# One stacked bias product for each expert output, and a gate product whose weights stay in the array

### Which function is being tuned?

```python
def _L0_ffn_ref(hidden_states, gate_w, w1, b1, w2, b2, sw1, sb1, sw2, sb2):      # 8 experts of 128, top 2, and a shared one of 512
    xf = x.reshape(-1, x.shape[-1])
    scores = softmax(xf @ gate_w.T, axis=-1)
    topk_w, topk_i = top_k(scores, 2)
    topk_w = topk_w / (topk_w.sum(-1, keepdims=True) + 1e-20)
    combine = zeros((T, 8)).at[arange(T)[:, None], topk_i].add(topk_w)
    h1 = relu(einsum('th,ehf->tef', xf, w1) + b1)
    eo = einsum('tef,efh->teh', h1, w2) + b2
    y = einsum('te,teh->th', combine, eo)
    shared = relu(xf @ sw1 + sb1) @ sw2 + sb2
    return y + shared

def _L1_ffn_ref(x, attn_w, attn_b, gate_w, gate_b, w1, b1, w2, b2):              # two experts are chosen once, for all nodes
    aw = softmax(x @ attn_w + attn_b, axis=1)
    pooled = sum(x * aw, axis=1)
    gates = softmax(pooled @ gate_w + gate_b, axis=-1)
    g = gates masked to its top 2, divided by its sum
    h = gelu(einsum('bsd,edh->ebsh', x, w1) + b1)
    eo = gelu(einsum('ebsh,eho->ebso', h, w2) + b2)
    return einsum('ebso,be->bso', eo, g)
```

### Which lines change?

The gate product is turned round: the 8 columns of gate weights are now the stationary operand and 250 nodes move; ScalarE copies the 8x250 result to SBUF, and two small transposes bring it back to nodes by rows. The product stands in the middle of the first output pass, the transposes behind that pass. The bias products of the first expert layer become one of 73 rows, for which VectorE writes the combining weights once more to rows 64 to 71, and the rest of the biases is copied to the same rows once. In the last layer value and rest of the biases lie in rows 0 and 32 of one array, with zeros between, and one product of 33 rows takes both.

```diff
-        self.vb = sb.weights("vb", [40, D])
+        self.vb = sb.weights("vb", [73, D])
...
-                                  ([(vb[0:EX + 1, :], b2_rows), (vb[32:32 + EX, :], b2_rows[0:EX, :])], *(a[:] for a in self.vb))]
+                                  ([(vb[0:EX + 1, :], b2_rows), (vb[32:32 + EX, :], b2_rows[0:EX, :]), (vb[64:65 + EX, :], b2_rows)], *(a[:] for a in self.vb))]
...
+        if t == 3:
+            dve.wait_ge(self.w.s_lo, 2)
+            dve.tensor_copy(self.vb[0][64:73, :], self.vb[1][64:73, :].bitcast(F32)).then_inc(self.s_vb, 1)
...
-        cw = sb("cw", [40, 2, P], F32R)
+        cw = sb("cw", [73, 2, P], F32R)
+        gt = sb("gt", [EX, 2 * P], F32)
...
-                for h in range(2):
-                    ins = product(pe, banks[:P, 5, EX * h:EX * (h + 1)], xt.parts(), vg, half_of(h), range(KT))
-                ins.then_inc(s_g, 1)
+                product(pe, banks[0:EX, 5, 0:2 * P], vg, xt.parts(),
+                        lambda w, x, c: (w[:, c, :], x[:, c, :, :].rearrange("p h n -> p (h n)")), range(KT)).then_inc(s_g, 1)
+
+            def gate_back(i):
+                pe.wait_ge(s_gt, i + 1)
+                for h in range(2):
+                    ins = pe.transpose(banks[:P, 5, EX * h:EX * (h + 1)], gt[:, h * P:(h + 1) * P], ident[:EX, :EX])
+                ins.then_inc(s_gb, 1)
...
                 pe.matmul(out, cw[:, h, :], vb[0][:, :], start=True, stop=False)
-                pe.matmul(out, cw[0:EX + 1, h, :], vb[1][0:EX + 1, :], start=False, stop=False)
                 for q, f in enumerate(order):
+                    if h == 0 and q == FT // 2 and i + 1 < NP:
+                        gate(i + 1)
...
                 for q in range(FT):
-                    if i == 0 and q == 3:
+                    if i == 0 and q == 1:
+                        gate_back(0)
+                    if i == 0 and q == 4:
                         chosen(0)
                     hidden(i, q)
...
                 output(i, 0)
                 if i + 1 < NP:
-                    gate(i + 1)
+                    gate_back(i + 1)
                 output(i, 1)
...
+            def gate_out(i):
+                act.wait_ge(s_g, i + 1)
+                if i:
+                    act.wait_ge(s_gb, i)
+                act.copy(gt[:, :], banks[0:EX, 5, 0:2 * P]).then_inc(s_gt, 1)
...
+                dve.tensor_copy(cw[64:64 + EX, :, :], tr)
                 dve.tensor_copy(cw[0:EX, :, :], tr).then_inc(s_c1, 1)
...
-                    if i == 0 and q == 1:
+                    if i == 0 and q == 2:
                         combining(0)
...
-        vb = last.weights("vb", [1, TOP, D])
+        vb = [last(f"vb{a}", [parts, TOP, D], dt) for a, (parts, dt) in enumerate(((33, F32R), (1, F32)))]
...
-        one_r = last("one_r", [1, P + 1], F32R)
+        one_r = last("one_r", [33, P + 1], F32R)
...
-                    for a in range(2):
-                        ins = pe.matmul(acc_o, one_r[:, 0:P], vb[a][:, j, :], start=False, stop=a == 1)
-                    ins.then_inc(s_o, 1)
+                    pe.matmul(acc_o, one_r[:, 0:P], vb[0][:, j, :], start=False, stop=True).then_inc(s_o, 1)
...
-            dve.wait_ge(s_u, NT)
-            dve.memset(one_r[:, :].bitcast(F32), 1.0).then_inc(s_one, 1)
...
+            dve.wait_ge(s_u, NT)
+            dve.memset(one_r[:, :].bitcast(F32), 1.0)
+            dve.memset(vb[0][:, :, :].bitcast(F32), 0.0).then_inc(s_one, 1)
+            dve.wait_ge(s_one, 1)
             hidden(0)
```

More of the change, by code:

```diff
@@ L1581, in __init__ @@
         self.s_zero = k.sem("s_moe_zero")
+        self.s_vb = k.sem("s_moe_vb")
         self.s_small = k.sem("s_moe_small")
@@ L1653, in experts_phase @@
         g0 = sb("g0", [P, 8, 2], F32)
-        cw = sb("cw", [40, 2, P], F32R)
+        cw = sb("cw", [73, 2, P], F32R)
+        gt = sb("gt", [EX, 2 * P], F32)
         stats = PairStats(k, sb, "st2", x, mean, rstd, again)
         s_c0, s_g, s_gs, s_ge = sem("c0"), sem("g"), sem("gs"), sem("ge")
+        s_gt, s_gb = sem("gt"), sem("gb")
         s_ct, s_c1, s_cc = sem("ct"), sem("c1"), sem("cc")
@@ L1673, in _ @@
             pool.wait_ge(s_c0, 2)
-            pool.memset(cw[0:EX + 1, :, :].bitcast(F32), 1.0).then_inc(s_c0, 1)
+            pool.memset(cw[0:EX + 1, :, :].bitcast(F32), 1.0)
+            pool.memset(cw[64:65 + EX, :, :].bitcast(F32), 1.0).then_inc(s_c0, 1)
             pool.wait_ge(s_c0, 3)
@@ L1694, in chosen @@
                 for h in range(2):
-                    ins = pe.transpose(banks[0:EX, 5, 128 + h * P:128 + (h + 1) * P], g1[:, 7, h, :], ident[:P, :P])
+                    ins = pe.transpose(banks[0:EX, 5, 256 + h * P:256 + (h + 1) * P], g1[:, 7, h, :], ident[:P, :P])
                 ins.then_inc(s_ct, 1)
@@ L1713, in hidden @@
                 if f < EX:
-                    ins = pe.matmul(bank[:, 2 * P:4 * P], sel_r[:, f, :], cw[:, :, :].rearrange("p h n -> p (h n)"),
+                    ins = pe.matmul(bank[:, 2 * P:4 * P], sel_r[:, f, :], cw[0:40, :, :].rearrange("p h n -> p (h n)"),
                                     start=True, stop=True)
@@ L1721, in output @@
                 out = banks[:P, 6 + h, :]
+                if i == 0 and h == 0:
+                    pe.wait_ge(early.s_vb, 1)
                 pe.matmul(out, cw[:, h, :], vb[0][:, :], start=True, stop=False)
-                pe.matmul(out, cw[0:EX + 1, h, :], vb[1][0:EX + 1, :], start=False, stop=False)
                 for q, f in enumerate(order):
+                    if h == 0 and q == FT // 2 and i + 1 < NP:
+                        gate(i + 1)
                     if i == 0 and h == 0 and q % 2 == 0:
@@ L1751, in weights_exp @@
                 act.activation(g1[:, 1], g1[:, 0], ACT.Exp).then_inc(s_ge, 1)
+            gate_out(0)
             weights_exp(0)
@@ L1782, in _ @@
                     xt.high(act, i + 1, s_h, FT * i + FT)
+                    gate_out(i + 1)
                     weights_exp(i + 1)
@@ L1801, in choose @@
                 many = iota8[:, :].unsqueeze(1).to_broadcast([P, 2, EX])
-                dve.wait_ge(s_g, i + 1)
+                dve.wait_ge(s_gb, i + 1)
                 if i:
@@ L1831, in combining @@
                     dve.wait_ge(s_h, FT * i)
-                tr = banks[0:EX, 5, 128:128 + 2 * P].rearrange("p (h n) -> p h n", n=P)
+                tr = banks[0:EX, 5, 256:256 + 2 * P].rearrange("p (h n) -> p h n", n=P)
+                dve.tensor_copy(cw[64:64 + EX, :, :], tr)
                 dve.tensor_copy(cw[0:EX, :, :], tr).then_inc(s_c1, 1)
@@ L2072, in piece @@
         def piece(n, a):
-            return v2[a][:, n * HT:(n + 1) * HT, :] if n < TOP else vb[a][:, :, :]
+            if n == TOP:
+                return (vb[0][0:1, :, :], vb[0][32:33, :, :], vb[1][:, :, :])[a]
+            return v2[a][:, n * HT:(n + 1) * HT, :]
         def hidden_weights(a, f):
@@ L2110, in _ @@
                 sp.dma_start(piece(j, 2), w2[ds(e, 1)].rearrange("a (c p) f -> p (a c) f", p=128)).then_inc(s_vin[j], 16)
-                sp.dma_start(vb[2][:, j, :], b2[ds(e, 1), :]).then_inc(s_vin[TOP], 16)
+                sp.dma_start(vb[1][:, j, :], b2[ds(e, 1), :]).then_inc(s_vin[TOP], 16)
             for t in range(NT):
@@ L2399, in _ @@
                 act.wait_ge(s_vin[n], 16 * TOP if n == TOP else 16)
+                if n == TOP:
+                    act.wait_ge(s_one, 1)
                 act.copy(piece(n, 0), piece(n, 2)).then_inc(s_vh, 1)
```

### What did one profiled run look like?

How to read it: one execution, slowest core, us unless ns; L and a number is a source line. 1 busy time by engine, 2 the same in 40 slices (tenths; PEclk the granted TensorE clock), 3 DMA queues, 4 the chain that set the end, 5 groups by cost and what they waited for, 6 DMA issues and landing times. The chain is left out here.

```text
span 1503.2 us, 29184 instructions
## 1 busy us (share of the span) xinstructions
PE 1376.5 (92%) x10530; PEld 1008.3 (67%) x10530; DVE 923.1 (61%) x2219; ACT 588.0 (39%) x900; POOL 101.3 (7%) x95
## 2 busy tenths in 40 slices
PE   4899998999989999989999799999599999999598
PEld 1455455555567666658888788888388877777475
DVE  6866556676647787766649544343376683567743
ACT  1111111111169999965433422232054433344452
POOL 0000000000010000006330520000000003000000
PEclk9999999999999999999999899999799999999699
DMA  8977778878640000001013100000300302113101
GB/s 249 313 265 233 227 246 253 275 259 276 217 119 31 2 2 2 3 30 49 1 35 138 56 1 1 1 1 1 90 1 1 96 19 73 41 31 112 29 28 41
DMA packets 90370, 144.67 MB, mean 96 GB/s; under 512 B 21786, under 2 KB 26394, under 8 KB 90250
## 3 DMA queue, kind: packets, MB, share of 16 engines
q1 hardware_dynamic: 85094, 130.95, 26.9%
q10 hardware_dynamic: 5156, 12.08, 2.6%
HBM read 134.76 MB, written 8.24 MB: 95 GB/s over the span
## 5 line engine op out<-in xcount | busy, mean ns | idle before, releaser
L386 PE MATMUL banks<-raw,oh_d 128*64 128x512 f32 (+1 forms) x720 | 194.0, 614 | 31.4 <-DMA raw<-in_edge_attr_dram 31.3
L300 DVE TENSOR_SCALAR oh_s<-iota_s,src_f 128x1250 bf16<-128x1250 f16 x360 | 195.7, 544 | 0.6 <-issue 0.6
L298 DVE TENSOR_SCALAR oh_d<-iota_s,dst_f 128x64 f32<-128x64 f16 x360 | 90.4, 251 | 106.6 <-PE banks L386 75.1
L381 PEld LDWEIGHTS banks<-oh_s,oh_d 128*64 128x64 bf16 (+1 forms) x1080 | 67.0, 113 | 126.2 <-issue 111.1
L381 PE MATMUL banks<-oh_s,oh_d 128*64 128x418 bf16 (+1 forms) x1080 | 133.2, 352 | 12.4 <-DVE oh_s L300 12.4
L1071 DVE SCALAR_TENSOR_TENSOR er<-er,counts 125x500 f32<-125x500 f32 x160 | 101.1, 675 | 40.8 <-ACT er L1058 39.3
L1045 ACT ACTIVATE er<-banks,five 125x1000 f32<-125x1000 f32 x100 | 109.1, 1091 | 21.8 <-PE banks L991 19.5
L1058 ACT ACTIVATE er<-er,five 125x1000 f32<-125x1000 f32 x100 | 112.3, 1124 | 0.0
L1004 PE MATMUL banks<-er,vs 125*32 125x250 f32 x1600 | 104.5, 378 | 1.5 <-DVE er L1071 1.5
L386 PEld LDWEIGHTS banks<-raw,oh_d 128*64 128x64 f32 (+1 forms) x720 | 51.6, 138 | 57.0 <-issue 42.0
L587 PE MATMUL banks<-moe_v2h,moe_ht 128*125 128x512 f32 x240 | 79.5, 406 | 0.0
(11 more groups left out here) (500 smaller groups left out, 3341.4 us busy)
## 6 DMA issues: line engine op xcount, KB each, us to landing
raw<-in_edge_attr_dram SPq DMA_DIRECT2D x360, 256.0 KB, 5.8
gn_all<-in_f_w_dram SPq DMA_DIRECT2D x8, 512.0 KB, 7.3
edge_counts<-cst ACTq DMA_DIRECT2D x5, 610.4 KB
gn_cin<-edge_counts SPq DMA_DIRECT2D x10, 305.2 KB
rows_x<-in_x_dram ACTq DMA_DIRECT2D x10, 250.0 KB
edge_sums<-es ACTq DMA_DIRECT2D x10, 250.0 KB
gn_ein<-edge_sums SPq DMA_DIRECT2D x10, 250.0 KB
out_dram<-rows_z SPq DMA_DIRECT2D x10, 250.0 KB
```

The lines of the kernel that those rows point to most:

```text
L298: dve.tensor_scalar(oh_d[:, c, 0:hi - lo], iota_s[:, t * P + lo:t * P + hi], dst_f[:, ds(g, 1)], None, ALU.is_equal)
L300: dve.tensor_scalar(oh_s[:, c, 0:N], iota_s[:, 0:N], src_f[:, ds(g, 1)], None, ALU.is_equal).then_inc(s_oh[c], 8)
L381: pe.matmul(banks[lo:hi, 4 * s + b, 0:SW], oh_db[:, 2 * j + w, 0:hi - lo], oh_s[:, 2 * j + w, b * SW:(b + 1) * SW], start=start, stop=stop ...
L386: ins = pe.matmul(banks[lo:hi, 4 * s + 3, :], oh_d[:, 2 * j + w, 0:hi - lo], raw[:, NS * half + 2 * j + w, :], start=start, stop=stop, ski ...
```

### What were the times without the change?

| | |
|---|---|
| median of three runs | 1504.27 us |
| profiled execution, its own time | 1505.42 us |
| its span | 1503.2 us |
| mean granted TensorE clock | 0.964 of full speed |
| TensorE busy | 1376.5 us (92%), 10530 matmuls |
| VectorE busy | 923.1 us (61%) |
| ScalarE busy | 588.0 us (39%) |
| first expert layer | from about 831 to 1067 us |
| last layer's output passes | from about 1434 us to the end |

### What was predicted before the run?

TensorE was taken to set the pace where the change acts. Terms -6.8 - 4.2 - 2.4 + 1.6 + 0.8 = -11.0 us took 1504.3 to 1493.3 us, range 1488.5 to 1498 us.

### Faster or slower?

Run time went down by 1.0%.

The changed kernel takes 1490.19 us (median of five runs, 1485.36 to 1492.84), the kernel before 1502.27 us (five runs, 1499.51 to 1504.55). The ratio is 0.9899, with a 95% interval of 0.987 to 0.9928: about 15.2 us less, between 10.8 and 19.5. (Two more executions brought the median of the kernel before from 1504.27 to 1502.27 us.) The forecast was 11.0 us less, 1493.3 us. The profiled execution took 1487.22 us, with a span of 1485.4 us.

The account below looks back on a forecast made before the run.

Parts of the forecast that it names:

- The clock: the step that failed: Expert layer's old gate: 24 products of 8 columns priced at 2.6 us, with no gain from the granted clock counted.
- The last layer: Last output products: one of two bias products, starting 0.34 us apart, goes 20 times: -6.8 us.
- The larger memset: Ahead of the last output products: sits before work for which VectorE has slack, so it costs nothing.
- The expert layer's biases: Expert layer's output passes: the second bias product, 0.42 us, goes ten times: -4.2 us.
- The gate: Expert layer: 2.6 us becomes 1.4 us plus 0.6 us for transposes; 0.6 us saved in four later pairs: -2.4 us.
- VectorE's second copy of the combining weights: Expert layer: a 0.40 us copy that TensorE soon waits for, paid in full in four pairs: +1.6 us.
- The first pair: Expert layer: no gate saving; the turn back waits, so choice and first combining come later: +0.8 us.
- The strongest way to a slower kernel: Wait before each pair's fourth feature grows, clock halves: 20 us lost against 11, 1513 us; slower by over 0.2%: chance 0.03.

### Why was the prediction right in direction and came out too small?

The forecast was 11.0 us less; 15.2 us less was measured (1502.27 to 1490.19 us, ratio 0.9899, interval 10.8 to 19.5 us). The main cause of the gain is as forecast: the change takes work out of a gapless stream on TensorE. By the traces that work, less what the change adds, is worth 12.3 us at full clock. What the forecast left out is the granted clock, which it took as a danger of the change and not as a part of its gain; it is worth about 5 us more, by two estimates below.

**The clock: the step that failed.** The forecast priced the old gate product at its own 2.6 us and put the loss of clock behind it at nothing. The traces show otherwise. Three traces have the gate product of 24 times 8 columns: the kernel before, the kernel with the last layer's part alone, and the one with the expert layer's bias part alone. In those, the granted clock fell from 2.4 to 1.2 GHz behind 7 of the 12 gates of later pairs. Each fall cost 1.5 to 3.0 us, in all 3.0, 7.6 and 4.6 us in the three traces. Five traces have no such product (the changed kernel, it with 65 rows in the last layer, it without the second copy, the gate part alone, and the old gate made to move 128 columns): no fall behind any of 20 gates. The last of these narrows the cause: same number of products, same 0.11 us from one to the next, same place, but 128 columns moved instead of 8, and no fall behind its four gates. It is one trace, so that the narrow products bring the fall is well supported and not proved.

The timed runs agree. The missing share of the granted clock times the span estimates what half clock costs in one execution. Its mean is 52.2 and 51.8 us in the two sets of 19 runs of the kernel before, and 46.7 us in the five runs of the changed kernel: about 5 us less. It is 47.6 us with the gate part alone and 46.0 us with the old gate made to move 128 columns, ten runs each; with the biases of the expert layer changed alone, and so with the old gate, it is 52.5 us. With the last layer's part alone it is 48.8 us, although the old gate is there too; that is not explained, and such a mean is good to 1 or 2 us. These means count the whole kernel, the edge stage with its 6.3 us between the two traces included.

TensorE counted as busy without a gap in front of every fall, so the forecast's search for waits could not find it. The Trainium skill says on its page "TensorE: Matmul & The Clock Gate", section "What's actually happening", that the clock knows two states, 1.2 and 2.4 GHz, set by how busy TensorE has been recently. The two states agree with these traces: in the kernel before the granted clock reads 1.00 from 1004 to 1008 us and 0.50 from 1012 to 1016 us. Here, though, the busy time of TensorE in the profile was full in front of the fall (4.00 us of 4.00), so it does not foretell one.

**The last layer: 6.8 us forecast, 4.7 us measured** (63.1 to 58.4 us from the first output product to the last bias product). The mis-sized term is the cost of the product taken out. The forecast took the distance between the starts of the two bias products, 0.34 us. Of these 0.34 us, 0.10 us came back behind the 33-row product that is left: the next product starts 0.43 us behind it, and started 0.32 us behind the second of the two one-row products. What went is 0.24 us for each output, about what any product costs in the stream (0.23 us). The forecast also said that the 33-row product still needs its change of shape on both sides, and that is right: with 65 rows instead of 33 another 0.39 us went, 1.63 us for an output instead of 2.02, and 7.4 us in twenty. The larger memset, put at nothing, shows no cost in the trace of the last layer's part alone: the stage in front of the output passes took 371.3 us there and 370.8 us before.

**The expert layer's biases: 4.2 us forecast, about 7.2 us measured.** The same term, mis-sized the other way. The forecast took out one product at 0.42 us and let the other keep its price. But the product of 73 rows is cheaper than the one of 40 was. Between full products, in the last pair, it has 0.23 us on each side; elsewhere the next product starts 0.31 to 0.34 us behind it, where 0.42 us stood behind each of the 40-row and 9-row products, the one after that comes 0.10 us sooner, and the way in is 0.07 us shorter behind a gate. With the gate part alone the layer took 231.0 us and with the whole change 226.0; with the 2.2 us of the second copy, which the whole change pays and the gate part does not, that makes 7.2 us in ten outputs. On the page "TensorEngine Tiling (Array Packing)", section "Tiling Modes", the Trainium skill lists operation by 128, 64 or 32 rows and says that a change of mode, not just of tile, drains the engine. If a product of up to 64 rows runs in one of the smaller modes, which no run here shows, that rule would put a drain around those of 1, 9, 33 and 40 rows and none around those of 65 and 73; the distances here agree with that, 0.23 us on each side of a 65-row product and 0.32 and 0.43 us around a 33-row one.

**The gate: 2.4 us forecast, 3.4 us measured.** The turned product took 1.37 us, forecast as 1.4. The two transposes that turn the result back were put at 0.6 us and took 0.40 us. With this part alone the time from a pair's first bias product to that of its second output pass went from 11.97 to 11.12 us, four times.

**VectorE's second copy of the combining weights: 1.6 us forecast as its cost, 2.2 us measured.** Without it, the expert layer took 223.8 us instead of 226.0. That it lies on the path was right; the wait of TensorE grew from 0.45 to 0.99 us in the second pair, 0.54 us for a copy of 0.41 us. Why it costs more than it lasts is open.

**The first pair, whose choice of experts comes later: 0.8 us more forecast, 0.8 to 0.9 us more in the traces** (from the first turned rows to the first bias product 40.0 us before, 40.9 us with the gate part alone and with the whole change). But it is 40.0 to 40.6 us in the three other traces that leave the gate where it was, and 40.4 us with the new gate and without the second copy, so this term is no firmer than some tenths.

The terms at full clock sum to 4.7 + 7.2 + 3.4 - 2.2 - 0.8 = 12.3 us. That this is near the 11.0 us of the forecast is in part luck: 2.1 us too much in the last layer and 0.6 us too little for the copy stand against 3.0 us too little in the biases and 1.0 us too little in the gate. With the falls behind the gates of the three traces, 5 us on average, it makes 17 us. The measured interval of 10.8 to 19.5 us holds both 12.3 and 17 us, so the times alone do not show the share of the clock; it rests on the traces and on the granted clock of the timed runs.

The strongest way to a slower kernel, longer waits that bring the clock down in each pair, did not come: the wait did grow, to 0.99 us in the second pair, but the clock stayed full behind it.

### What carries over to other kernels?

A short product between full ones costs its shape as well as its columns: the distances around it tell it, and here a 65-row product was 0.39 us cheaper than a 33-row one. Before taking a product out, ask whether what stays keeps the change of shape; if so, count only 0.23 us, the pace of the stream. And read the granted clock behind stretches in which TensorE is busy with products of few columns: turning 24 products of 8 columns into 12 of 250 saved 0.85 us by itself in each later pair, and 1.5 to 3.0 us more wherever the clock used to fall.

### What did the runs show of the hardware?

- The granted clock can fall to half while TensorE shows no idle time: behind 24 products of 8 columns with a new stationary operand every 0.11 us it fell in 7 of 12 cases, in three traces. With 128 columns at the same pace it fell in none of 4, in one trace, and with 12 products of 250 columns in their place in none of 16, in four traces.
- Between 128-row products of 512 columns, 0.23 us apart, a product of 65 rows fits in at 0.23 us on both sides. One of 33 rows adds 0.39 us to its own 0.23 us (2.02 us for seven products, where the 65-row one gave 1.63). A pair of one-row products added about as much: 2.26 us for eight products, where the pace of 1.63 us for seven makes 1.86.
- The edge stage, with the same instructions in all eight traces, took 417.9 to 424.2 us, and the clock was at half for some 20 us of it in the longest and some 7 us in the shortest. A difference of some us between two single traces says nothing until the stages are compared one by one.
